# One stacked copy of k instead of two, 64 rows instead of 96 under the row maxima, and a written-out loop in an attention block kernel

## Chip, cores and metric

The kernel runs on one core of one Trainium2 chip. The metric is the device time of one execution in microseconds (us), the median of the runs taken. Lower is better.

## What is computed

`reference(x, txt, ...)` has three parts:

- **State space part.** For each of 64 channels `h`, a complex 64x64 matrix and a vector give a Krylov sequence of 512 vectors; its product with `C` (made from `x`) is a token block of shape (64, 64, 512): 64 batches, 64 tokens, 512 features.
- **Attention.** 77 text tokens are appended to the 64 tokens, so each batch has S = 141 tokens of 512 features. `h = h + attn(layernorm(h))`, with 32 query heads of 16 features in 8 groups; the 4 heads of a group share one k and one v head. Scores are `q.k/4`, softmax over 141 tokens, times v, then an output projection and a bias.
- **Feed-forward.** `h = h + layernorm(h) @ w.T + bias`, where `w` is a weight rounded to -1, 0 or 1 times its mean absolute value.

The output is `h`, shape (64, 141, 512), float32.

## The kernel before

**State space part** (`state_space_kernel`, lines 48 to 599): a first block, up to about 545 us, writes the 64 tokens of every batch to `kernel_tokens` in HBM. GpSimd also fills constants there, rows 64 to 95 of the stacks below among them (lines 235 to 239).

**Blocks part** (`blocks`, from line 720): two batches make a pair, 32 pairs. One *slot* is one pass through the four lists in `ORDER` (lines 643 to 678), one list for each of SyncE (SP, which issues all transfers), TensorE (PE), ScalarE (ACT), GpSimd (POOL) and VectorE (DVE). A word `S.2.1@0` is step S, part 2, batch 1 of the pair that is 0 after the slot's own; so one slot works on six pairs at once (`@-2` to `@3`). The order is written by hand; semaphores hold each step until its inputs are there. The list of TensorE, whole:

```
S.2.1@0 PV0.0.1@-1 Oa.2.0@-2 O.2.0@-2 E.15.1@-1 S.3.1@0 E.16.1@-1 V.0.0@1 E.17.1@-1 S.4.1@0 E.0.0@0 E.1.0@0 S.5.1@0
PV1a.0.1@-1 E.2.0@0 S.6.1@0 E.3.0@0 PV1b.0.1@-1 E.4.0@0 PV1.0.1@-1 E.5.0@0 V.1.0@1 E.6.0@0 S.7.1@0 E.7.0@0 S.8.1@0
T2.0.0@-2 E.8.0@0 E.9.0@0 T2.1.0@-2 E.10.0@0 F.0.0@-2 S.9.1@0 E.11.0@0 PV0a.0.0@0 F.1.0@-2 S.10.1@0 E.12.0@0 S.11.1@0
E.13.0@0 T1.0.0@2 T1.1.0@2 PV0b.0.0@0 S.12.1@0 E.14.0@0 S.13.1@0 T2.2.0@-2 T1.2.0@2 E.15.0@0 S.0.0@1 E.16.0@0 PV0.0.0@0
S.1.0@1 MT.0.1@0 E.17.0@0 QK.0.0@2 S.2.0@1 S.3.0@1 QK.1.0@2 E.0.1@0 S.4.0@1 E.1.1@0 S.5.0@1 QK.2.0@2 F.2.0@-2
PV1a.0.0@0 S.6.0@1 S.7.0@1 PV1b.0.0@0 S.8.0@1 QK.3.0@2 S.9.0@1 PV1.0.0@0 E.2.1@0 S.10.0@1 E.3.1@0 QK.4.0@2 S.11.0@1
E.4.1@0 Oa.0.0@-1 S.12.0@1 E.5.1@0 E.6.1@0 O.0.0@-1 S.13.0@1 E.7.1@0 E.8.1@0 Oa.1.0@-1 E.9.1@0 E.10.1@0 O.1.0@-1
S.0.1@1 E.11.1@0 S.1.1@1 E.12.1@0 MT.0.0@1 PV0a.0.1@0 E.13.1@0 E.14.1@0 PV0b.0.1@0
```

What the steps do, as far as the change or the reasoning touches them:

- **QK** (L899, 12 matmuls, 128 rows to 128 columns of the array, 282 columns streamed) and **V** (L917, 24 matmuls) project; **T1**, **T2** (L890, 8 each, 94 rows) transpose; **Oa/O** (L928, 6 each) and **F** (L938, 8) are output projection and feed-forward with 512 streamed columns.
- **SPILL** (L845) and **QKLOAD** (L846 to 858) on SP: q and k are written as two float16 pieces (high, low) to `stack_scratch` in HBM and read back stacked. `q_stack` rows 0 to 63 hold four blocks of 16 rows with the high and low piece of q in turn, the k stacks the high piece twice and then the low piece twice, so that one matmul over 64 rows gives all four products. Rows 64 and 65 of `q_stack` get the row maxima (two pieces) later; rows 66 to 95 are zero. `MROWS` is 96.
- **S** (L947 to 963): scores with queries on the partitions, for the maxima alone. Per batch 14 units: 11 "main" ones (0 to 10) of up to 3 matmuls of 128 queries (L962), 3 "rem" ones (11 to 13) of up to 12 matmuls onto 32 columns of the array each (L959) for the last 13 queries. `q_stack` is the stationary operand, `k_stack_max` (rows 64 to 95 zero) streams 141 columns. DVE takes the maximum of each unit (L1213); two PSUM banks alternate.
- **MP** (DVE), **MT** (PE, L968, 5 matmuls onto 16 columns), **MMOVE** (SP, L862): the maxima are split, transposed and written to rows 64 and 65 of `q_stack`.
- **E** (L971 to 993): transposed scores minus the maxima in one matmul over 96 rows with `k_stack_exp` stationary (L984), whose rows 64 and 65 hold -32768; units 0 and 1 are for the last 13 keys: four matmuls L989 and one L991 of 16 rows. ACT takes the exponential of each (L1051); two banks alternate.
- **PV..a/b** (L1008, L1012: 8 and 8 halves of 4 matmuls onto 32 columns each, float32) and **PV0/PV1** (L1017, L1019: two matmuls over 104 rows) sum with v and for the denominators.

`slots` (line 794) writes slots -3 to 3 out, then has a hardware loop (`Fori`) of 12 turns with two slots each (slots 4 to 27), then writes slots 28 to 33 out. In the loop the values waited for are computed from a register.

Of the kernel before, what the change touches and what calls it, by code (L numbers as in the profile page):

```python
# [7 lines left out]
F16 = mybir.dt.float16  # L8
# [5 lines left out]
P = 128  # L14
B, TK, TT, D = 64, 64, 77, 512
S = TK + TT
# [9 lines left out]
MROWS = 96  # L26
# [21 lines left out]
def state_space_kernel(nc, T, hk, c_t, a_t, b_t, log_dt, wq_t, bqk_t, bv_row, wo_t, b_out, wf_t, b_ffn):  # L48
# [8 lines left out]
    with ExitStack() as ctx:  # L57
# [71 lines left out]
        with nc.Block() as block:  # L129
# [52 lines left out]
            def _(pool):  # L182
# [51 lines left out]
                for par in range(2):  # L234
                    step(pool.memset(T.v_pad[par][:], 0.0))
                    step(pool.memset(T.qs[par][64:MROWS], 0.0))
                    step(pool.memset(T.ks_max[par][64:MROWS], 0.0))
                    step(pool.memset(T.ks_exp[par][64:MROWS], 0.0))
                    step(pool.memset(T.ks_exp[par][64:66], NEG))
                with pool.Fori(1, ITERS) as it:  # L240
                    build(it)

# [477 lines left out]
def blocks(nc, T, h_text, hk, out):  # L720
# [3 lines left out]
    with ExitStack() as ctx:  # L724
# [44 lines left out]
        q_hi = sem("qk_hi_ready")  # L769
        q_lo = sem("qk_lo_ready")  # L770
        spilled = [sem(f"stack_written{i}") for i in range(2)]
        stacked_exp = [sem(f"stack_exp_loaded{i}") for i in range(2)]
        stacked = [sem(f"stack_loaded{i}") for i in range(2)]
        written = sem("stack_write_seen")
        k_rem_ready = sem("k_rem_ready")
# [17 lines left out]

        def slots(eng, emit):

            turns = range((3 - REACH[0]) // 2, (PAIRS - REACH[1]) // 2)
            for i in range(-REACH[1], 2 * turns.start):
                emit(Pair(None, i))
            with eng.Fori(turns.start, turns.stop) as turn:
                emit(Pair(turn, 0))  # L800
                emit(Pair(turn, 1))
            for i in range(2 * turns.stop, PAIRS - REACH[0]):
                emit(Pair(None, i))

        def steps(engine, slot):
# [19 lines left out]
        with nc.Block() as block:  # L825
            @block.sync
            def _(sp):
                def emit(slot):
                    for kind, k, p, b in steps("SP", slot):
                        if kind == "LOAD":  # L830

                            if not p.first():
                                sp.wait_ge(lo_ready[1], p.at(NT))
                            for dst, src in h_parts(hx, p):
                                sp.dma_start(dst, src).then_inc(h_loaded, 16)
                        elif kind == "RELOAD":

                            if not p.first():
                                sp.wait_ge(taken["O"], p.at(NT))
                            for dst, src in h_parts(hr, p):  # L840
                                sp.dma_start(dst, src).then_inc(h_reloaded, 16)
                        elif kind == "SPILL":
                            sp.wait_ge(q_hi, p.at(R + 1, R + 1))
                            sp.wait_ge(q_lo, p.at(R + 1, R + 1))
                            sp.dma_start(scratch[p.par], qn[p.par][:]).then_inc(spilled[p.par], 16)  # L845
                        elif kind == "QKLOAD":  # L846

                            sp.wait_ge(spilled[p.par], p.half(16, 16))
                            sp.sem_inc(written, 1)
                            if not (p.turn is None and p.off < 2):  # L850
                                sp.wait_ge(e_done, p.at(2 * NEU, -2 * NEU))
                            src = scratch[p.par].rearrange("(g d) l c -> l d g c", g=G)
                            for j in range(4):
                                rows = slice(HD * j, HD * j + HD)
                                sp.dma_start(T.qs[p.par][rows, :, :], src[j % 2, :, :, 0:QC]).then_inc(stacked[p.par], 16)
                                sp.dma_start(T.ks_max[p.par][rows, :, :], src[j // 2, :, :, QC:]).then_inc(stacked[p.par], 16)
                            for j in range(4):
                                sp.dma_start(T.ks_exp[p.par][HD * j:HD * j + HD, :, :], src[j // 2, :, :, QC:]).then_inc(stacked_exp[p.par], 16)
                        elif kind == "MMOVE":
                            sp.wait_ge(taken["MT"], p.at(2, b + 1))  # L860
                            for piece in range(2):
                                sp.dma_start(T.qs[p.par][64 + piece:65 + piece, :, R * S * b:R * S * (b + 1)],  # L862
                                             mt[G * piece:G * piece + G].rearrange("g r t -> g (r t)")).then_inc(m_stacked, 16)
                        elif kind == "STORE":
                            sp.wait_ge(taken["F"], p.at(NT, k + 1))
                            dst = out.rearrange("(q b) t d -> q (b t) d", b=2)[bass.ds(p.at(1), 1)]
                            for a, z in STORE_RUNS:
                                sp.dma_start(dst[:, TILE * k + a:TILE * k + z, :].rearrange("q t d -> t q d"), h2[a:z, k:k + 1, :]).then_inc(out_stored[k], 16)
# [6 lines left out]
            def _(pe):  # L875
# [6 lines left out]
                def emit(slot):  # L882
                    for kind, k, p, b in steps("PE", slot):
# [58 lines left out]
                        elif kind == "S":  # L942
# [2 lines left out]
                            if not (p.first() and b == 0 and k < 2):  # L945
                                pe.wait_ge(s_max, p.at(2 * NSU, NSU * b + k - 1))
                            what, tiles = S_UNITS[k]  # L947
                            ks = T.ks_max[p.par]
                            for j, tile in enumerate(tiles):
                                if what == "main":  # L950
                                    r, g = tile
                                    lhs = T.qs[p.par][0:MROWS, g, R * S * b + S * r:R * S * b + S * r + P]
                                    dst = psc[k % 2][:, S * j:S * j + S]
                                else:

                                    g = tile
                                    for r in range(R):
                                        z = R * S * b + S * (r + 1)
                                        ins = pe.matmul(psc[k % 2][32 * r:32 * r + 32, S * j:S * j + S], T.qs[p.par][0:MROWS, g, z - 32:z],  # L959
                                                        ks[0:MROWS, g, S * b:S * b + S], start=True, stop=True)  # L960
                                    continue
                                ins = pe.matmul(dst, lhs, ks[0:MROWS, g, S * b:S * b + S], start=True, stop=True)  # L962
                            ins.then_inc(s_done, 1)
                        elif kind == "MT":
                            pe.wait_ge(mp_step, p.at(4, 2 * b + 2))
# [4 lines left out]
                        elif kind == "E":  # L970
                            h, g = E_UNITS[k]  # L971
                            if k == 0:

                                pe.wait_ge(taken["MT"], p.at(2, b + 1))
                                pe.wait_ge(k_rem_ready, p.at(2, b + 1))
                            if k == 2 and b == 0:
                                pe.wait_ge(stacked_exp[p.par], p.half(16 * 4, 16 * 4))
                            if k == 2:
                                pe.wait_ge(m_stacked, p.at(64, 32 * b + 32))
                            if not (p.first() and b == 0 and k < 2):  # L980
                                pe.wait_ge(e_exp, p.at(2 * NEU, NEU * b + k - 1))
                            c0 = R * S * b + 2 * S * h
                            if g < G:
                                ins = pe.matmul(pst[k % 2][:, 0:2 * S], T.ks_exp[p.par][0:MROWS, g, S * b:S * b + P],  # L984
                                                T.qs[p.par][0:MROWS, g, c0:c0 + 2 * S], start=True, stop=True)
                            else:
                                dst = pst[k % 2][0:G * REM, 0:2 * S]
# [268 lines left out]
def fusion_kernel(nc, c_t, txt, a_t, b_t, log_dt, wq_t, bqk_t, bv_row, wo_t, b_out, wf_t, b_ffn, out):  # L1256
    hk = nc.dram_tensor("kernel_tokens", (B, TK, D), F32).ap()
    with ExitStack() as ctx:
# [21 lines left out]
        T.f_qkv, T.f_out = sb("f_qkv", [P, 1], F32), sb("f_out", [P, 1], F32)  # L1280
        T.f_exp, T.f_ffn = sb("f_exp", [P, 1], F32), sb("f_ffn", [P, 1], F32)
        T.qs = [sb(f"q_stack{i}", [MROWS, G, 2 * R * S], F16) for i in range(2)]
        T.ks_max = [sb(f"k_stack_max{i}", [MROWS, G, 2 * S], F16) for i in range(2)]
        T.ks_exp = [sb(f"k_stack_exp{i}", [MROWS, G, 2 * S], F16) for i in range(2)]
        T.v_pad = [sb(f"v_pad{i}", [P, 2, 2, P], F32) for i in range(2)]
        state_space_kernel(nc, T, hk, c_t, a_t, b_t, log_dt, wq_t, bqk_t, bv_row, wo_t, b_out, wf_t, b_ffn)
        blocks(nc, T, txt, hk, out)
# [36 lines left out]
```

## Time and profile before

| | us |
|---|---|
| timed runs | 2407.56, 2423.70, 2422.14; median 2422.14 |
| the profiled execution's own time | 2384.28 |
| its span, first to last instruction | 2382.5 |
| granted TensorE clock, mean over the span | 0.975 of full |
| TensorE busy | 2235.3 (94%) |
| VectorE busy | 1687.6 (71%) |
| ScalarE busy | 987.9 (41%) |
| GpSimd busy | 826.7 (35%) |

Busy time is the union of the instructions' times. Matmuls overlap: one takes 227 ns from start to end, while the next may start 62 ns after it, so a busy TensorE says little, and starts have to be compared. "PE" is TensorE's matmuls, "PEld" its weight loads, "issue" a time in which the engine waited for nothing that the profile shows. The profiled execution is 1.6% below the median of the timed ones.

### The profile page before, as it was taken

To read this page: it belongs to the slowest core of one execution; us is meant where nothing else is said; L and a number is where in the kernel's file an instruction comes from. 1 tells how busy PE (TensorE), PEld (TensorE's weight loads), DVE (VectorE), ACT (ScalarE), POOL (GpSimd) and SP (SyncE) were. 2 spreads that over 40 slices of the span, in tenths; PEclk is the share of its full clock that TensorE was granted. 3 is DMA by queue.
4 is the path that set the end of the run, shared out by engine and by line. 5 is a ranking of instruction groups with operands and counts; after the bars stand their busy time and mean duration, and the time that the engine had idled before them with its cause. 6 is when DMAs were issued, how large, how long until landed. Compare 5 with 4: busy or idle time off the path is not lost.

```text
span 2382.5 us, 61756 instructions
## 1 busy us (share of the span) xinstructions
PE 2235.3 (94%) x21792; PEld 1611.7 (68%) x21792; DVE 1687.6 (71%) x3704; ACT 987.9 (41%) x2026; POOL 826.7 (35%) x933
## 2 busy tenths in 40 slices
PE   6999999994799999999999999999999999999997
PEld 6999999993566665656666666666666656666654
DVE  5444444462688787878788887878787878788774
ACT  2333333332355444444444444444444444444441
POOL 6000000002234443434443444444344434444434
PEclk8999999997899999999999999999999999999999
DMA  3110011103445454444444444545444444444431
GB/s 100 32 27 23 13 30 31 31 18 69 73 77 87 76 92 75 86 71 75 73 72 73 88 73 73 84 78 86 82 88 73 72 73 72 76 85 73 76 54 33
DMA packets 119899, 157.33 MB, mean 66 GB/s; under 512 B 22480, under 2 KB 70736, under 8 KB 119568
## 3 DMA queue, kind: packets, MB, share of 16 engines
q1 hardware_dynamic: 119696, 154.24, 36.5%
q8 instruction: 174, 2.85, 0.5%
q14 instruction: 29, 0.24, 0.0%
HBM read 103.03 MB, written 49.97 MB: 64 GB/s over the span
## 4 chain that ended last, share of the span: by engine, by line
PE 70%; issue 2%; DVE 2%; DMA 1%; SPq 0%; ACT 0%; POOL 0%; DVEq 0%; ACTq 0%
PE p_gen L928 11%; PE p_gen L899 10%; PE p_gen L938 7%; PE p_scores_t L984 6%; PE p_scores L962 6%; PE p_attn_out L1008 6%; PE p_row_sums L1012 5%; PE p_gen L917 3%; PE p_gen L890 3%; PE p_row_sums L1017 3%; PE p_scores_t L989 3%; PE p_attn_out L1019 3%; PE p_scores L959 2%; PE p_scores_t L991 1%; DMA k_stack_max<-stack_scratch 1%
## 5 line engine op out<-in xcount | busy, mean ns | idle before, releaser
L1051 ACT ACTIVATE probs_t<-p_scores_t,f_exp 128x282 f32<-128x282 f32 (+1 forms) x1152 | 536.5, 494 | 733.4 <-PE p_scores_t L984 635.1
L1213 DVE TENSOR_REDUCE row_max<-p_scores 128x3 f32<-128x423 f32 (+1 forms) x896 | 493.5, 567 | 167.0 <-PE p_scores L962 100.6
L928 PE MATMUL p_gen<-wo_t,attn_out_t 128*94 128x512 f16 x1152 | 279.3, 384 | 0.0
L962 PE MATMUL p_scores<-k_stack_max,q_stack 96*128 96x141 f16 x2048 | 232.5, 227 | 48.6 <-issue 31.2
L984 PE MATMUL p_scores_t<-q_stack,k_stack_exp 96*128 96x282 f16 x1024 | 272.5, 288 | 3.8 <-ACT probs_t L1051 2.3
L899 PE MATMUL p_gen<-normed_t,wq_t 128*128 128x282 f16 x1920 | 261.8, 286 | 1.5 <-ACT qk_f L1034 0.8
L962 PEld LDWEIGHTS p_scores<-k_stack_max,q_stack 96*128 96x128 f16 x2048 | 158.4, 99 | 148.8 <-issue 60.0
L1097 POOL TENSOR_TENSOR qk_pieces<-qk_f,qk_pieces 128x282 f16<-128x282 f32 x160 | 113.7, 710 | 335.1 <-DVE qk_pieces L1176 335.0
L1080 POOL TENSOR_TENSOR normed_pieces<-h_rows,normed_pieces 94x512 f16<-94x512 f32 x96 | 111.4, 1161 | 328.7 <-ACT normed_pieces L1058 328.6
L899 PEld LDWEIGHTS p_gen<-normed_t,wq_t 128*128 128x128 f16 x1920 | 184.6, 98 | 44.3 <-issue 1.0
L928 PEld LDWEIGHTS p_gen<-wo_t,attn_out_t 128*94 128x94 f16 x1152 | 143.0, 124 | 90.0 <-issue 6.0
L1034 ACT ACTIVATE qk_f<-p_gen,bq,f_qkv 128x282 f32<-128x282 f32 x160 | 93.8, 586 | 234.3 <-PE p_gen L899 234.3
L938 PE MATMUL p_gen<-wf_t,normed_t 128*94 128x512 f16 x768 | 185.3, 385 | 2.1 <-DVE normed_t L1161 2.1
L1088 POOL TENSOR_TENSOR h_again<-h_again,bo 94x512 f32<-94x512 f32 x96 | 122.2, 1274 | 171.2 <-DMA h_again<-in_txt 171.2
L1012 PE MATMUL p_row_sums<-probs_t,ones_half 128*32 128x282 f32 x2048 | 179.3, 404 | 1.8 <-issue 1.5
L346 PE MATMUL s_pq<-step_krylov,step_t 128*128 128x129 f32 (+6 forms) x896 | 179.7, 295 | 0.0
L1008 PE MATMUL p_attn_out<-probs_t,v_pad 128*32 128x282 f32 x2048 | 178.2, 416 | 1.2 <-ACT probs_t L1051 1.2
L984 PEld LDWEIGHTS p_scores_t<-q_stack,k_stack_exp 96*128 96x128 f16 x1024 | 92.6, 98 | 93.4 <-ACT probs_t L1051 29.3
L345 PE MATMUL s_pa<-step_t,step_krylov 128*128 128x128 f32 x768 | 153.5, 283 | 0.0
L513 DVE COPY step_krylov<-s_pq 128x512 f32<-128x512 f32 x112 | 77.5, 692 | 99.8 <-PE s_pq L346 99.3
L1235 DVE RECIPROCAL row_sum_inv<-p_row_sums 128x94 f32<-128x94 f32 x128 | 94.7, 740 | 75.4 <-PE p_attn_out L1019 75.3
L203 POOL TENSOR_TENSOR a_raw<-a_raw,half_steps 128x512 f32<-128x512 f32 x16 | 16.8, 1048 | 374.0 <-DVE half_steps L371 370.0
(163 smaller groups left out, 4268.6 us busy)
## 6 DMA issues: line engine op xcount, KB each, us to landing
q_stack<-stack_scratch SPq DMA_DIRECT2D x128, 282.0 KB, 8.1
stack_scratch<-qk_pieces SPq DMA_DIRECT2D x32, 705.0 KB, 3.4
out_h<-h_after_attention SPq DMA_DIRECT2D x96, 160.0 KB
k_stack_max<-stack_scratch SPq DMA_DIRECT2D x128, 70.5 KB, 9.1
k_stack_exp<-stack_scratch SPq DMA_DIRECT2D x128, 70.5 KB, 11.7
kernel_tokens<-k_out SPq DMA_DIRECT2D x32, 256.0 KB, 3.7
h_rows<-kernel_tokens SPq DMA_DIRECT2D x32, 128.0 KB
h_rows<-in_txt SPq DMA_DIRECT2D x32, 128.0 KB
```

The costliest lines, as they stand in the source:

```text
L345: pe.matmul(pa[c][:, h, :], nx[c][:, h, 0:P], dt_[c][:, h, :], start=True, stop=True)
L346: ins = pe.matmul(pq[c][:, h, 0:P + n], dt_[c][:, h, :], nx[c][:, h, 0:P + n], start=True, stop=True)
L899: ins = pe.matmul(gen[bank_of(kind, k)][:, 0:2 * S], T.wq[:, lw, f, k, :], xt[1][:, lx, f, :], start=(n == 0), stop=(n == 3 * KB - 1))
L928: ins = pe.matmul(gen[bank_of("O", k)][0:TILE, :], ot[p.par][:, lo_, r, TILE * k:TILE * k + TILE], T.wo[:, lw, r, :], start=(r == 0 and n ...
L938: ins = pe.matmul(gen[bank_of(kind, k)][0:TILE, :], xt[2][:, lx, f, TILE * k:TILE * k + TILE], T.wf[:, f, :], start=(n == 0), stop=(n == 2 ...
L962: ins = pe.matmul(dst, lhs, ks[0:MROWS, g, S * b:S * b + S], start=True, stop=True)
L984: ins = pe.matmul(pst[k % 2][:, 0:2 * S], T.ks_exp[p.par][0:MROWS, g, S * b:S * b + P], T.qs[p.par][0:MROWS, g, c0:c0 + 2 * S], start=True ...
L1008: pe.matmul(pso[rows, 0:2 * S], T.v_pad[p.par][:, b, parity, rows], pt[b][:, 2 * q + parity, cols], start=(parity == 0), stop=False, skip_ ...
L1012: pe.matmul(psd[rows, 0:2 * S], T.ones_half[:, parity, :], pt[b][:, 2 * q + parity, cols], start=(parity == 0), stop=False, skip_group_che ...
L1051: act.activation(pt[b][0:rows, g, 2 * S * h:2 * S * h + 2 * S], pst[k % 2][0:rows, 0:2 * S], ACT.Exp, scale=T.f_exp[0:rows, 0:1]).then_inc ...
L1088: pool.tensor_tensor(hr[:, k, :], hr[:, k, :], T.bo[0:TILE], ALU.add).then_inc(bias_added[1], 1)
L1213: dve.tensor_reduce(mx[:].rearrange("p r g -> p (r g)")[:, j0:j0 + n], psc[k % 2][:, 0:S * n].rearrange("p (j t) -> p j t", j=n), AX.X, AL ...
```

## The change

One `k_stack` per parity replaces `k_stack_max` and `k_stack_exp`; its rows 64 and 65 hold -32768, rows 66 to 95 zero. S reads rows 0 to 63 of both operands, E still 96. QKLOAD has 8 transfers instead of 12, and the wait for the second copy's semaphore goes. `slots` no longer has the hardware loop: all 37 slots are written out, and all values waited for are constants. The lists in `ORDER` stay.

```diff
                     step(pool.memset(T.qs[par][64:MROWS], 0.0))
-                    step(pool.memset(T.ks_max[par][64:MROWS], 0.0))
-                    step(pool.memset(T.ks_exp[par][64:MROWS], 0.0))
-                    step(pool.memset(T.ks_exp[par][64:66], NEG))
+                    step(pool.memset(T.ks[par][64:MROWS], 0.0))
+                    step(pool.memset(T.ks[par][64:66], NEG))
...
-            turns = range((3 - REACH[0]) // 2, (PAIRS - REACH[1]) // 2)
-            for i in range(-REACH[1], 2 * turns.start):
-                emit(Pair(None, i))
-            with eng.Fori(turns.start, turns.stop) as turn:
-                emit(Pair(turn, 0))
-                emit(Pair(turn, 1))
-            for i in range(2 * turns.stop, PAIRS - REACH[0]):
+            for i in range(-REACH[1], PAIRS - REACH[0]):
                 emit(Pair(None, i))
...
                                 sp.dma_start(T.qs[p.par][rows, :, :], src[j % 2, :, :, 0:QC]).then_inc(stacked[p.par], 16)
-                                sp.dma_start(T.ks_max[p.par][rows, :, :], src[j // 2, :, :, QC:]).then_inc(stacked[p.par], 16)
-                            for j in range(4):
-                                sp.dma_start(T.ks_exp[p.par][HD * j:HD * j + HD, :, :], src[j // 2, :, :, QC:]).then_inc(stacked_exp[p.par], 16)
+                                sp.dma_start(T.ks[p.par][rows, :, :], src[j // 2, :, :, QC:]).then_inc(stacked[p.par], 16)
...
-                            ks = T.ks_max[p.par]
+                            ks = T.ks[p.par]
                             for j, tile in enumerate(tiles):
                                 if what == "main":
                                     r, g = tile
-                                    lhs = T.qs[p.par][0:MROWS, g, R * S * b + S * r:R * S * b + S * r + P]
+                                    lhs = T.qs[p.par][0:4 * HD, g, R * S * b + S * r:R * S * b + S * r + P]
...
-                                        ins = pe.matmul(psc[k % 2][32 * r:32 * r + 32, S * j:S * j + S], T.qs[p.par][0:MROWS, g, z - 32:z],
-                                                        ks[0:MROWS, g, S * b:S * b + S], start=True, stop=True)
+                                        ins = pe.matmul(psc[k % 2][32 * r:32 * r + 32, S * j:S * j + S], T.qs[p.par][0:4 * HD, g, z - 32:z],
+                                                        ks[0:4 * HD, g, S * b:S * b + S], start=True, stop=True)
                                     continue
-                                ins = pe.matmul(dst, lhs, ks[0:MROWS, g, S * b:S * b + S], start=True, stop=True)
+                                ins = pe.matmul(dst, lhs, ks[0:4 * HD, g, S * b:S * b + S], start=True, stop=True)
...
-                            if k == 2 and b == 0:
-                                pe.wait_ge(stacked_exp[p.par], p.half(16 * 4, 16 * 4))
...
-                                ins = pe.matmul(pst[k % 2][:, 0:2 * S], T.ks_exp[p.par][0:MROWS, g, S * b:S * b + P],
+                                ins = pe.matmul(pst[k % 2][:, 0:2 * S], T.ks[p.par][0:MROWS, g, S * b:S * b + P],
                                                 T.qs[p.par][0:MROWS, g, c0:c0 + 2 * S], start=True, stop=True)
```

## Rows read from the trace of the kernel before

**Rows 1.** The page: busy time of the engines.
```profile
PE 2235.3 (94%) x21792; PEld 1611.7 (68%) x21792; DVE 1687.6 (71%) x3704; ACT 987.9 (41%) x2026; POOL 826.7 (35%) x933
```
**Rows 2.** The page: the chain that ended last, shares by engine.
```profile
PE 70%; issue 2%; DVE 2%; DMA 1%; SPq 0%; ACT 0%; POOL 0%; DVEq 0%; ACTq 0%
```
**Rows 3.** The waits (engine, line, releaser: us in total, times, longest).
```profile
ACT probs_t L1051 <- PE p_scores_t L984: 635.1, 506, 9.9
...
PE p_scores L962 <- issue: 31.2, 11, 3.2
```
**Rows 4.** TensorE's timeline (start us, length us) at a loop turn's end.
```profile
1151.77 0.66 PE L1012 MATMUL p_row_sums<-probs_t,ones_half 128*32 128x282 f32 x8
1155.07 0.44 PE L962 MATMUL p_scores<-k_stack_max,q_stack 96*128 96x141 f16 x3 [2.65 <-issue]
```
**Rows 5.** The chain: the first output projection of slots 2 to 4.
```profile
708.31 2.59 PE p_gen L928 x12
...
761.07 2.59 PE p_gen L928 x12
...
783.68 2.86 issue
...
818.52 2.59 PE p_gen L928 x12
```
**Rows 6.** The chain: the same of slots 12 to 14.
```profile
1266.99 2.59 PE p_gen L928 x12
...
1319.84 2.59 PE p_gen L928 x12
...
1376.32 2.59 PE p_gen L928 x12
```
**Rows 7.** The chain: the same of slots 28 and 30.
```profile
2145.46 2.59 PE p_gen L928 x12
...
2251.68 2.59 PE p_gen L928 x12
```
**Rows 8.** The page's DMA queues: packets, MB, share of 16 engines.
```profile
q8 instruction: 174, 2.85, 0.5%
q14 instruction: 29, 0.24, 0.0%
```
**Rows 9.** TensorE's timeline: S between L984, L989 and the 16-row L991.
```profile
1162.44 0.35 PE L962 MATMUL p_scores<-k_stack_max,q_stack 96*128 96x141 f16 x3
1162.62 0.64 PE L989 MATMUL p_scores_t<-qk_pieces,k_rem 128*104 128x282 f16 x4
1163.20 0.32 PE L991 MATMUL p_scores_t<-row_max_t,rem_select 16*104 16x282 f16 x1
1163.44 0.68 PE L989 MATMUL p_scores_t<-qk_pieces,k_rem 128*104 128x282 f16 x4
1164.06 0.32 PE L991 MATMUL p_scores_t<-row_max_t,rem_select 16*104 16x282 f16 x1
1164.31 0.36 PE L962 MATMUL p_scores<-k_stack_max,q_stack 96*128 96x141 f16 x3
```
**Rows 10.** TensorE's timeline: S and E in turn, then the 16-column L968.
```profile
1206.44 0.35 PE L962 MATMUL p_scores<-k_stack_max,q_stack 96*128 96x141 f16 x3
1206.63 0.28 PE L984 MATMUL p_scores_t<-q_stack,k_stack_exp 96*128 96x282 f16 x1
1206.84 0.39 PE L968 MATMUL p_gen<-ident,row_max_pieces 128*16 128x128 f16 x4
```
**Rows 11.** Groups by shape (x count | busy, mean ns | idle before).
```profile
L984 PE MATMUL p_scores_t<-q_stack,k_stack_exp 96*128 96x282 f16 x1024 | 272.5, 288 | 3.8 <-ACT probs_t L1051 2.3
L962 PE MATMUL p_scores<-k_stack_max,q_stack 96*128 96x141 f16 x2048 | 232.5, 227 | 48.6 <-issue 31.2 <-DMA k_stack_max<-stack_scratch 13.4 <-DVE row_max L1213 4.0
```
**Rows 12.** SP's timeline: issuing the loads of the second copy.
```profile
1166.42 1.86 SPq L858 DMA_DIRECT2D k_stack_exp<-stack_scratch  x4
```
**Rows 13.** The chain at the start of the blocks part.
```profile
588.93 11.26 DMA k_stack_max<-stack_scratch
```

More of the change, by code:

```diff
@@ L771, in blocks @@
         spilled = [sem(f"stack_written{i}") for i in range(2)]
-        stacked_exp = [sem(f"stack_exp_loaded{i}") for i in range(2)]
         stacked = [sem(f"stack_loaded{i}") for i in range(2)]
@@ L1282, in fusion_kernel @@
         T.qs = [sb(f"q_stack{i}", [MROWS, G, 2 * R * S], F16) for i in range(2)]
-        T.ks_max = [sb(f"k_stack_max{i}", [MROWS, G, 2 * S], F16) for i in range(2)]
-        T.ks_exp = [sb(f"k_stack_exp{i}", [MROWS, G, 2 * S], F16) for i in range(2)]
+        T.ks = [sb(f"k_stack{i}", [MROWS, G, 2 * S], F16) for i in range(2)]
         T.v_pad = [sb(f"v_pad{i}", [P, 2, 2, P], F32) for i in range(2)]
```

## The prediction

> **What bounds the kernel now.** First the busy times: TensorE at 94% with VectorE next at 71% [rows 1]. Then the chain that ended last: 70% of the span is TensorE's own, and no other engine has more than 2% of it [rows 2]. Then the waits: the long ones are ScalarE waiting for TensorE (635 us), not the other way; the one on TensorE that counts is 31.2 us in 11 pieces before L962, and nothing that the profile shows ends it ("issue") [rows 3]. So a change of TensorE's time counts nearly in full, and I look at starts of matmuls, since a busy engine tells nothing of gaps between overlapping ones.
>
> The 11 pieces are the 11 backward branches of a loop of 12 turns. L1012 stops at 1152.43 (1151.77 + 0.66) and L962 goes on at 1155.07 [rows 4]. The slots say what each costs: slot 12 lasts 1319.84 - 1266.99 = 52.85 us, slot 13, which ends in a branch, 56.48 [rows 6]. The written-out slots without a stall last as long as slot 12: slot 2 takes 52.76 [rows 5], slots 28 and 29 together 106.22, which is 53.1 each [rows 7]. So registers instead of constants in the waits cost TensorE nothing.
>
> **The loop written out.** The 24 slots of the loop run from 818.52 to 2145.46, 1326.9 us [rows 5, 7]. At 52.8 each they would take 1267.2, so 59.7 us are lost: some 3.6 at each of 11 branches (56.48 - 52.85), 39 in all, and 21 elsewhere. But written-out code isn't free of stalls. Slot 3 lasts 57.45 us with an "issue" piece of 2.86 in the middle of a run of transposes, where no wait stands [rows 5]. I read both as TensorE waiting for its instructions. The instruction queue q8 moved 2.85 MB in 174 blocks of 16 KB [rows 8], which is 65 bytes for each of TensorE's 21792 matmuls and as many weight loads [rows 1]; the other engines ran far fewer instructions, and the loop's code was run twelve times, so it seems to be fetched anew at each turn. Then taking the branches away leaves the number of fetches about where it is. The four full written-out slots lose 52.76 + 57.45 + 106.22 - 4 x 52.8 = 5.2 us [rows 5, 7], 1.3 each; over 24 slots that is 31 us. The gain is 59.7 - 31 = 28 us. Its bounds: 59 (every slot like slot 2) and a loss of 52 (every slot like slot 3, 24 x 4.65 = 112 against 59.7). The other engines' code, which has its own queue with 29 packets in the whole run [rows 8], has to be fetched all along as well; slots 2, 3, 28 and 29 are written out for them too, so the 1.3 us hold that.
>
> By the Trainium skill ("Runtime: NRT & Kernel Launch", Instruction fetch mechanics) a taken branch breaks a strictly sequential prefetch, while crossing a block of 256 instructions in straight code is mostly hidden. The branch agrees with the gap of 2.65 us in rows 4; by the second half of the rule the gain would be all 59 us (the whole then 2447), and the 2.86 us in slot 3 speak against that.
>
> **64 rows under S.** Fewer rows don't shorten a matmul: three L962 start 62 ns apart, since L989 starts 0.18 us after the first of three [rows 9], and 141 columns at 2.4 GHz are 59 ns. No gain there. What may cost is the change of shape. Where 96, 104 and 128 rows alternate over the full width, there is no pause: L962 to L984 takes 1206.63 - 1206.44 = 0.19 for three [rows 10]. Where the rows drop to 16 there is one. The last of four L989 starts at about 1163.26 - 0.285 = 1162.98 (its end less its length); L991 should follow 0.12 later and comes at 1163.20, 0.22 later: a pause of 0.10. Back from 16 rows it is 1163.44 - 1163.20 = 0.24, a pause of 0.12 to 0.13, and 0.25 to L962 [rows 9]. A change to few columns costs the same: L984 to L968 takes 0.21 instead of 0.12, 0.09 more [rows 10]. So the array pauses some 93 ns when the class of the shape changes. The classes seem to be 128 (94 to 128 rows) and something smaller for 16; 64 rows stand nowhere in this trace. Bounds for one change to or from 64 rows: 0 (as between 96 and 128) and 0.13 us (out of 16 rows). A gain is excluded, as S uses the same rows 0 to 63 each time and E needs them too. I take 0.093: 64 rows fill exactly half of the array, as 16 columns fit in a part of it, while 94 or more don't fit in half.
>
> The Trainium skill has this as a rule ("TensorEngine Tiling (Array Packing)", Tiling Modes): 64x128 is a mode of its own, and changing the mode, not just the tile, drains the engine. It gives no price; rows 9 and 10 do.
>
> How often: I walk TensorE's list once around and count neighbours that are in one class now and would not be. Into a 64-row unit: from E eight times, F two, QK two, O one, PV1 one, and once from PV1a to a "rem" unit (both 32 columns wide now): 15. Out of one: to E nine times, to its 104-column units two, QK three, PV0 and PV1 two, T1 one: 17. Where S meets L991, L968, L1008 or L1012, or main meets rem, there is a pause already. So 32 new pauses per slot, 3.0 us at 0.093, and 32 slots' worth of pairs: **+95 us**. With 0.13 on the 17 ways out it would be 115. What could hide it: TensorE idling for ScalarE before L984 comes to 3.8 us in all, for VectorE before L962 to 4.0 [rows 11]; no cover. ScalarE and VectorE only get more room.
>
> **One copy of k.** Four issues go, 1.86 us of SP's queue per pair [rows 12]. Behind them stand RELOAD, LOAD, two STOREs and the second MMOVE; the first MMOVE is ahead of QKLOAD. TensorE's only idle time for a transfer at S is 13.4 us for the k stack, at the start, and at E there is none worth a row [rows 11], so 0. At the start the first load of the k stack takes 11.26 us on the chain [rows 13], but it is issued ahead of the removed ones, so they can hold it back by sharing the engines alone: 0 to 2 us, twice; I take 1 in all. The wait removed has the other copy's, now waited for by S, long behind it: 0. S and E of one pair read the same k, and the next load waits for all E of two pairs before, as now: no new wait. Two fewer fills on GpSimd lie beside the state space part, whose chain is TensorE: 0.
>
> **Sum.** 95 - 28 - 1 = +66 us on the profiled execution's 2384.3: 2450. The timed runs stand higher, median 2422.1, by 38 us. I can't see where those are. Some may be longer stalls at branches, which would go; I keep 28 of the 38 and get 2384 + 28 + 66 = **2478 us**, 2.3% slower than the median.
>
> **Rivals**, each from 2384 + 28 = 2412:
> - *No pause at 64 rows.* The engine treats 64 as it treats 96, and only the branches go: 2412 - 29 = 2383, 1.6% faster. For it: 94, 96, 104 and 128 rows mix freely [rows 9, 10]. Against: 16 rows don't. It decides from the point at which the 1024 pauses (32 slots of 32) cost less than the 29 us gained, 0.028 us each.
> - *A cheap pause and clean code.* 0.045 each (46 us) and the full 59 of the loop: 2412 + 46 - 60 = 2398; with either one alone it is 2430 or 2447. This group is "no change", around 2415.
> - *Straight code starves.* Each slot loses 4.65 as slot 3 did [rows 5], on top of the pauses: 2412 + 95 + 52 = 2559. Without pauses it would still be 2464. Against it: slots 2 and 29 lose nothing.
>
> **Numbers.** Forecast 0.70; no pause 0.14; cheap pause 0.10; starving 0.06. About 1% is what a measurement of this kernel can tell from no change; the three timed runs before spread by 0.7%. Faster by over 1% (below 2398): most of the first rival, 0.12. Within 1% (to 2446): the rest of it, the second, and the forecast's edge, 0.14. Slower: 0.74. The range goes from 2390 (just above the first rival) to 2530 (pauses of 0.13 on the ways out, +20, and written-out slots that gain nothing, +28); the forecast's own is 2445 to 2520.
>
> **What would show it.** Right: L984 to L962 starts 0.21 us apart instead of 0.12, and three L962 to L984 0.28 instead of 0.19; slots of 55.8 us and more; no "issue" gaps every second slot, but single ones of 1 to 3 us at places without a wait; q8 near 170 blocks, q14 several times its 29 packets; VectorE and ScalarE at the same busy time. Wrong: slots of 52.8 (no pause), or slots mostly over 58 with gaps inside groups (fetching).

## The result, and the profile after

The changed kernel takes 2423.3 us in the median (2416.0 to 2428.1, 42 runs) where the kernel before takes 2407.5 (2380.4 to 2429.9, 42 runs): a ratio of 1.0081, 95% interval 1.0068 to 1.0094. It is slower by 0.8%, some 19 us. The forecast of 2478 us is 2.3% above the 2422.1 of the three runs then known and 2.9% above the 2407.5 of all 42. The changed kernel's profiled execution takes 2427.8 us, with a span of 2425.8; for that one I had said 2450, which is 66 us above the kernel before, and it is 43.

The page after, against [rows 1] and [rows 8]:

```profile
span 2425.8 us, 55081 instructions
...
PE 2321.4 (96%) x21792; PEld 1583.2 (65%) x21792; DVE 1699.1 (70%) x3704; ACT 1001.8 (41%) x2026; POOL 820.9 (34%) x931
...
q8 instruction: 149, 2.44, 0.5%
q14 instruction: 71, 0.58, 0.1%
```

The same 21792 matmuls, and TensorE busier: 2321 us for 2235. The other engines' busy times hardly move. TensorE's instructions come in 149 blocks instead of 174 (the register arithmetic of the waits is gone), the other engines' in 71 instead of 29.

TensorE's timeline (start us, length us) at the place of [rows 10]:

```profile
1217.87 0.36 PE L952 MATMUL p_scores<-k_stack,q_stack 64*128 64x141 f16 x3
1218.16 0.29 PE L972 MATMUL p_scores_t<-q_stack,k_stack 96*128 96x282 f16 x1
1218.39 0.36 PE L952 MATMUL p_scores<-k_stack,q_stack 64*128 64x141 f16 x3
1218.68 0.29 PE L972 MATMUL p_scores_t<-q_stack,k_stack 96*128 96x282 f16 x1
1218.90 0.39 PE L958 MATMUL p_gen<-ident,row_max_pieces 128*16 128x128 f16 x4
```

Three S and the step to E take 0.29 us instead of 0.19; from E to the next S it is 0.23 where no pause would be 0.12. So the pause is there both ways. Note that busy time doesn't tell it from work: matmuls overlap, and a pause of 0.1 us lies under the end of the one before.

The chain after, with the first output projection of slots 27 to 30 (compare [rows 5 to 7]):

```profile
2121.86 2.59 PE p_gen L918 x12
...
2178.04 2.59 PE p_gen L918 x12
2234.20 2.59 PE p_gen L918 x12
2290.37 2.59 PE p_gen L918 x12
```

56.18, 56.16 and 56.17 us. All 28 slots from the second on are between 56.16 and 56.19; from the first of these starts (717.5) to 2290.2 it is 1572.7 us for 28 slots, where the kernel before took 1543.4. **Not one slot has a stall.** That is what I had wrong: 28 x (56.17 - 52.85) = 93 us of pauses came in, and all of the 1543.4 - 28 x 52.85 = 64 us of stalls went. The granted clock of this stretch is whole too (start and end, length, busy times of the engines, then the granted TensorE clock, DMA share, GB/s):

```profile
717.51:2290.20 1572.69, 1568.94 (x15401) 938.47 (x15400) 1250.05 (x2706) 718.89 (x1483) 657.62 (x755) 1.00 0.40 71
```

The rest of the 43.3 us between the two spans is 9.4 before slot 2 and 4.6 behind slot 29. The 4.6 are pauses: behind slot 29 w96 below takes 131.0 us and w64two, with 64 rows, 135.5. Of the 9.4, 3.2 lie ahead of the first score matmul, where there is no pause; what makes up the rest isn't shown.

### The profile page after: what moved, and what is told of

It reads as the page before. It is cut to its first block, busy times and chain, and to the rows that moved or that the text cites. A ratio compares the mean times of both kernels' runs of the same rounds, so it can differ in the third digit from the quotient of the medians.

```text
span 2425.8 us, 55081 instructions
## 1 busy us (share of the span) xinstructions
PE 2321.4 (96%) x21792; PEld 1583.2 (65%) x21792; DVE 1699.1 (70%) x3704; ACT 1001.8 (41%) x2026; POOL 820.9 (34%) x931
## 2 busy tenths in 40 slices
DMA packets 101484, 148.01 MB, mean 61 GB/s; under 512 B 20432, under 2 KB 52304, under 8 KB 101136
## 4 chain that ended last, share of the span: by engine, by line
PE 73%; DVE 1%; ACT 1%; DMA 1%; issue 1%; SPq 0%; POOL 0%; DVEq 0%; ACTq 0%
PE p_gen L918 10%; PE p_gen L889 10%; PE p_scores L952 8%; PE p_scores_t L972 8%; PE p_gen L928 7%; PE p_attn_out L996 6%; PE p_row_sums L1000 5%; PE p_gen L907 4%; PE p_scores_t L977 3%; PE p_row_sums L1005 3%; PE p_gen L880 2%; PE p_attn_out L1007 2%; PE p_scores L949 2%; PE p_scores_t L979 1%; PE p_gen L958 1%; ACT probs_t L1039 1%
## 5 line engine op out<-in xcount | busy, mean ns | idle before, releaser
L1039 ACT ACTIVATE probs_t<-p_scores_t,f_exp 128x282 f32<-128x282 f32 (+1 forms) x1152 | 551.6, 495 | 749.6 <-PE p_scores_t L972 631.2
L972 PE MATMUL p_scores_t<-q_stack,k_stack 96*128 96x282 f16 x1024 | 271.8, 291 | 6.6 <-ACT probs_t L1039 2.1
L918 PE MATMUL p_gen<-wo_t,attn_out_t 128*94 128x512 f16 x1152 | 274.3, 379 | 0.0
L952 PE MATMUL p_scores<-k_stack,q_stack 64*128 64x141 f16 x2048 | 237.8, 227 | 15.9 <-DMA k_stack<-stack_scratch 12.4
L952 PEld LDWEIGHTS p_scores<-k_stack,q_stack 64*128 64x128 f16 x2048 | 120.2, 95 | 185.5 <-issue 126.5
L972 PEld LDWEIGHTS p_scores_t<-q_stack,k_stack 96*128 96x128 f16 x1024 | 91.0, 97 | 125.7 <-issue 28.8
L1000 PE MATMUL p_row_sums<-probs_t,ones_half 128*32 128x282 f32 x2048 | 170.5, 401 | 0.0
```

The costliest lines, as they stand in the source:

```text
L918: ins = pe.matmul(gen[bank_of("O", k)][0:TILE, :], ot[p.par][:, lo_, r, TILE * k:TILE * k + TILE], T.wo[:, lw, r, :], start=(r == 0 and n ...
L952: ins = pe.matmul(dst, lhs, ks[0:4 * HD, g, S * b:S * b + S], start=True, stop=True)
L972: ins = pe.matmul(pst[k % 2][:, 0:2 * S], T.ks[p.par][0:MROWS, g, S * b:S * b + P], T.qs[p.par][0:MROWS, g, c0:c0 + 2 * S], start=True, st ...
L1000: pe.matmul(psd[rows, 0:2 * S], T.ones_half[:, parity, :], pt[b][:, 2 * q + parity, cols], start=(parity == 0), stop=False, skip_group_che ...
L1039: act.activation(pt[b][0:rows, g, 2 * S * h:2 * S * h + 2 * S], pst[k % 2][0:rows, 0:2 * S], ACT.Exp, scale=T.f_exp[0:rows, 0:1]).then_inc ...
```

## The experiments

All but the last compare two copies of k with one, the loop with written-out slots, and the rows under S. "Slots" are the times from one first output projection to the next in the profiled execution, "stalls" their sum over slots 2 to 29 above the clean slot. The last two columns say what the stalls are made of. "Idle" is the sum of TensorE's gaps of over 0.15 us. "Clock" is what the low clock costs: half of the time in which TensorE was busy while the granted clock was at 1.2 instead of 2.4 GHz. Up to 7 us are neither.

| kernel | slots | rows | copies | median us | ratio to before (95%) | clean slot | stalls | idle | clock |
|---|---|---|---|---|---|---|---|---|---|
| before | loop | 96 | 2 | 2407.5 | 1 | 52.85 | 64 | 43 | 14 |
| w96 | written | 96 | 2 | 2346.8 | 0.9767 (0.9713 to 0.9822) | 52.77 | 34 | 20 | 11 |
| w66 | written | 66 | 2 | 2350.9 | 0.9789 (0.9733 to 0.9845) | 52.79 | 28 | 17 | 9 |
| loop64 | loop | 64, main units | 2 | 2493.3 | 1.0389 (1.0323 to 1.0455) | 56.08 | 72 | 42 | 25 |
| w64two | written | 64 | 2 | 2429.2 | 1.0116 (1.0062 to 1.0169) | 56.17 | 15 | 6 | 8 |
| changed | written | 64 | 1 | 2423.3 | 1.0081 (1.0068 to 1.0094) | 56.17 | 0 | 0 | 0 |
| half64 | written | 66 and 64 | 1 | 2383.3 | 0.9897 (0.9839 to 0.9955) | 54.89 | 1 | 1 | 0 |
| one66 | written | 66 | 1 | 2330.7 | 0.9688 (0.9644 to 0.9732) | 52.79 | 10 | 6 | 0 |
| late96 | written | 96 | 2, later | 2327.6 | 0.9668 (0.9612 to 0.9724) | 52.76 | 13 | 7 | 2 |

The first four (w96, w66, loop64, w64two) were timed beside one another, and one66, half64 and late96 in a second group. The kernel before had a median of 2403.3 us beside the first and 2411.4 beside the second, so a difference across the groups is less sure, by some us, than one within a group.

### w96: the loop alone

```diff
-            for i in range(-REACH[1], 2 * turns.start):
-                emit(Pair(None, i))
-            with eng.Fori(turns.start, turns.stop) as turn:
-                emit(Pair(turn, 0))
-                emit(Pair(turn, 1))
-            for i in range(2 * turns.stop, PAIRS - REACH[0]):
+            for i in range(-REACH[1], PAIRS - REACH[0]):
                 emit(Pair(None, i))
```

> Only the loop written out; two copies of k and 96 rows under S, as before. Theory 1 (the changed kernel's two effects just add: 32 pauses of 0.104 us per slot, 106 us in all, against the loop's stalls): every slot is 52.8 us, none has a gap without a wait, and the time is 106 us below the changed kernel, some 2318 us. Theory 2 (straight code starves at the old pace, as slot 3 of the kernel before did, and it is the pauses that give the fetching its time): slots between 52.8 and 57.5 with gaps of 1 to 3 us, on average 1.3 us too long, 2350 to 2360 us.

2346.8 us beside 2403.3 of the kernel before in the same comparison: 56 us less. TensorE's timeline in slot 8:

```profile
1052.43 0.26 PE L884 MATMUL p_gen<-ident,normed_pieces 94*128 94x94 f16 x2
1055.72 0.76 PE L884 MATMUL p_gen<-ident,normed_pieces 94*128 94x94 f16 x14 [3.04 <-issue]
```

Two of sixteen transposes, which stand in one step with no wait between them, then 3.04 us of nothing, as in slot 3 before [rows 5]. Between slots 2 and 30 there are nine gaps of over 0.9 us in this trace, and a block on TensorE's instruction queue starts at each, from 2.1 us before to 0.4 us after the engine falls idle. The block itself takes 1.2 to 1.6 us, and TensorE goes on 1.3 to 1.6 us after its end, at every one of the nine. So the length of a gap is set by when its block starts.

Idle time isn't all of a stall. Two slots with nearly the same gap (the gaps, the slots, and 3.4 us behind the first gap):

```profile
1166.18 1.24 PE L1013 MATMUL p_attn_out<-probs_t,v_rem 104*128 104x282 f32 x2 [1.60 <-issue]
1140.67:1196.87 56.20, 54.57 (x552) 34.91 (x551) 44.46 (x97) 25.21 (x53) 23.58 (x28) 0.97 0.46 77
1166.30:1169.70 3.40, 3.40 (x16) 2.04 (x17) 1.76 (x4) 0.50 (x1) 2.43 (x3) 0.50 0.46 138
```

```profile
1433.77 0.24 PE L884 MATMUL p_gen<-ident,normed_pieces 94*128 94x94 f16 x2 [1.65 <-issue]
1409.20:1463.78 54.58, 52.91 (x552) 34.30 (x551) 44.46 (x97) 25.21 (x53) 23.58 (x28) 1.00 0.46 79
```

The first slot is 3.43 us too long, the second 1.81. Behind the first gap the granted clock was 0.50 for 3.4 us (1.2 instead of 2.4 GHz) with TensorE busy all through, which costs 1.7 us; behind the second it stayed whole. The same holds for the slot with 3.04 us: it is 4.76 too long, 3.04 of gap and 1.7 of clock. In the kernel before, slot 3 is 4.7 us too long with a gap of 2.86 [rows 5] and again 3.4 us at half clock. The prediction read all of that as waiting for instructions.

Over the 28 slots the stalls are 1511.7 - 28 x 52.77 = 34 us, 1.2 each. So theory 2 holds for this kernel: straight code at this pace starves now and then, at the rate that I had read from slots 2, 3, 28 and 29. But in the changed kernel it doesn't.

### loop64: the rows alone

```diff
-                                    lhs = T.qs[p.par][0:MROWS, g, R * S * b + S * r:R * S * b + S * r + P]
+                                    lhs = T.qs[p.par][0:64, g, R * S * b + S * r:R * S * b + S * r + P]
...
-                                ins = pe.matmul(dst, lhs, ks[0:MROWS, g, S * b:S * b + S], start=True, stop=True)
+                                ins = pe.matmul(dst, lhs, ks[0:64, g, S * b:S * b + S], start=True, stop=True)
```

> Only the rows: the main units of S (L962) over 64 rows, the units onto 32 columns still over 96, the loop and both copies as before. 31 new pauses per slot. Theory 1: slots without a branch 52.85 + 31 x 0.104 = 56.1 us, those with one some 3.6 more, and 100 to 105 us above the kernel before, near 2510 us. Rival (the loop's stalls and the pauses share time: a TensorE that pauses lets the branch's fetch go ahead): the gap at the branch shrinks well below 3 us, and the time is nearer 2470.

2493.3 us, 90 more than before in the timed runs; the spans of the profiled executions differ by 111 (2493.1 and 2382.5). The slots without a stall are few here (2 and 27 to 29) and last 56.08 us, 3.23 above 52.85 and 3.31 above the 52.77 of written-out slots with 96 rows: 0.104 to 0.107 for each of 31 pauses, as expected. All others are at 56.83 or more. The gaps at the branches haven't shrunk (the waits after; compare [rows 3]):

```profile
PE p_scores L962 <- issue: 31.2, 11, 3.1
```

31.2 us in 11 pieces, the same to the tenth. The rival is wrong for the branches. The stalls don't shrink in the loop but grow, 72 us for 64, and the growth is in the clock (25 for 14). That the timed difference is 90, below both the 103 expected and the profiles' 111, lies within what timed runs of a kernel with the loop spread by (these four from 2486 to 2506).

### w66: is it 64, or any change?

```diff
-                                    lhs = T.qs[p.par][0:MROWS, g, R * S * b + S * r:R * S * b + S * r + P]
+                                    lhs = T.qs[p.par][0:66, g, R * S * b + S * r:R * S * b + S * r + P]
```

and the same in the three other operands of S, on top of w96.

> Written out, two copies, S over 66 rows instead of 96 (rows 64 and 65 of that copy of k are zero). Theory 1 (the pause belongs to a class of at most 64 rows): no new pauses, the same slots and time as with 96 rows, near 2318. Rival (any change of the number of rows, or reading fewer rows, costs): pauses of 0.09 us between 66 and 96 rows, slots of 56.1 us, near 2423.

TensorE's timeline, at the place of [rows 10]:

```profile
1194.37 0.35 PE L956 MATMUL p_scores<-k_stack_max,q_stack 66*128 66x141 f16 x3
1194.56 0.28 PE L978 MATMUL p_scores_t<-q_stack,k_stack_exp 96*128 96x282 f16 x1
1194.68 0.35 PE L956 MATMUL p_scores<-k_stack_max,q_stack 66*128 66x141 f16 x3
```

0.19 and 0.12 us again, no pause, and 2350.9 us, the time of w96 within its spread. Two rows more than 64 and the whole cost is gone. The Trainium skill ("TensorEngine Tiling (Array Packing)", Tiling Modes) has 64x128 as a mode of its own and a drain on a change of mode; w66 and w64two agree, and price it.

### w64two: rows and loop, with both copies

```diff
-                                    lhs = T.qs[p.par][0:MROWS, g, R * S * b + S * r:R * S * b + S * r + P]
+                                    lhs = T.qs[p.par][0:64, g, R * S * b + S * r:R * S * b + S * r + P]
```

and the same in the other operands of S, on top of w96.

> The changed kernel but with two copies of k loaded, as before (written out, 64 rows). Theory 1 (the second copy cost nothing): slots of 56.17 us and the changed kernel's time within 3 us, 2423. Rival (the 18 MB less of transfers are what keeps the straight code free of stalls): gaps of 1 to 3 us return in some slots and the time is 2440 or more.

2429.2 us. The rows cost 2429.2 - 2346.8 = 82 us in written-out code (spans: 2431.1 - 2348.9 = 82). The slots are 3.40 us longer, 95 us over 28, but the stalls are 15 us instead of 34. The chain in slot 8, where w96 lost 3.04 us:

```profile
1048.35 2.59 PE p_gen L922 x12
...
1072.17 1.91 issue
...
1109.68 2.59 PE p_gen L922 x12
```

1.91 us of idle time are left of it. This slot itself is no shorter for that: it lasts 61.33 us, 5.16 too long, since the granted clock is at 0.50 for 6.8 us behind the gap. Fewer and shorter gaps over all the slots make the difference (idle 6 us for 20, clock 8 for 11). TensorE's stream has the same instructions in w96, in this kernel and in the changed one (21792 matmuls and weight loads, 1070 semaphore instructions each), so the same blocks end at the same places. What differs is TensorE's pace, and then the transfers. Both matter: a slower pace more than halves the stalls, and without the second copy they are gone in the changed kernel. (The pages have 157.33 MB moved before and 148.01 after the change, 9.3 less, not the 18 of the expectation.) The time falls by 6 us for that copy (ratios 1.0116 and 1.0081, whose intervals touch; the profiles show it better: slots 2 to 29 take 1587.4 and 1572.7 us; but the spans differ by 5.3 only, as the changed kernel comes to slot 2 9.2 us later, which isn't explained).

### one66: one copy without the pauses

One copy as in the changed kernel, but the maxima and the -32768 stand two rows further on, so that S can read 66 rows, the last two of them zero.

```diff
-                    step(pool.memset(T.ks[par][64:66], NEG))
+                    step(pool.memset(T.ks[par][64:68], NEG))
+                    step(pool.memset(T.ks[par][64:66], 0.0))
...
-                                sp.dma_start(T.qs[p.par][64 + piece:65 + piece, :, R * S * b:R * S * (b + 1)],
+                                sp.dma_start(T.qs[p.par][66 + piece:67 + piece, :, R * S * b:R * S * (b + 1)],
...
-                                    lhs = T.qs[p.par][0:4 * HD, g, R * S * b + S * r:R * S * b + S * r + P]
+                                    lhs = T.qs[p.par][0:66, g, R * S * b + S * r:R * S * b + S * r + P]
```

> One copy of k as in the changed kernel, written out, but the row maxima and the -32768 stand in rows 66 and 67, rows 64 and 65 are zero in both operands, S reads 66 rows: no change of shape class and 8 loads instead of 12. Theory 1 (pauses depend on the class alone; the second copy's transfers delay the fetching of instructions): slots of 52.8 us, fewer and shorter gaps than the 33 us of the written-out kernel with two copies, between 2315 and 2340 us. Theory 2 (it was the pauses that gave the fetching its time, and the transfers matter little): the same gaps as with two copies, 2345 to 2350 us.

2330.7 us, ratio 0.9688 (0.9644 to 0.9732): 3.8% faster than the changed kernel and 3.1% than the one before. The chain shows two slots of 52.80 us without a stall, as most are:

```profile
1399.45 2.59 PE p_gen L919 x12
...
1452.25 2.59 PE p_gen L919 x12
...
1505.05 2.59 PE p_gen L919 x12
```

The stalls are 10 us where w66 has 28, with the same instructions but four loads fewer per pair. So the removed copy does take stalls away without any pauses to help. It isn't all: 10 us stay, and with the pauses 0.

### half64: the price by dose

On top of one66, S of batch 1 reads 64 rows, S of batch 0 66:

```diff
-                                    lhs = T.qs[p.par][0:66, g, R * S * b + S * r:R * S * b + S * r + P]
+                                    lhs = T.qs[p.par][0:(64 if b else 66), g, R * S * b + S * r:R * S * b + S * r + P]
```

and the same in the other operands.

> The same kernel, but S of each pair's batch 1 reads 64 rows and S of batch 0 66. Walking TensorE's list this way gives 20 new pauses per slot instead of 32. If the price is per change of class (0.104 us): slots of 52.8 + 2.1 = 54.9 us where nothing else stalls, and 32 x 2.1 = 67 us above the kernel with 66 rows throughout, less what the fetching gains from the slower pace. If the price were per 64-row matmul (half of them): 54.5 us and 53 us. If only the first change in a slot cost: 52.8.

The chain:

```profile
1427.23 2.59 PE p_gen L919 x12
...
1482.12 2.59 PE p_gen L919 x12
```

54.89 us: 2.10 above 52.79, which is 20 times 0.105. The changed kernel's 56.17 is 3.38 above it, 32 times 0.106. The price goes by the number of changes of class, not by the matmuls of 64 rows (54.5 us by that). The time is 2383.3, 53 us above one66: 67 us of pauses, less the 9 of stalls that the slower pace takes away (10 in one66, 1 here), make 58, and the spans of the profiled executions differ by 57.7; the timed difference is 5 less, within what timed runs of one kernel differ by.

### late96: the number of transfers, or their place?

```diff
-        SPILL.0.0@2 STORE.2.0@-2 MMOVE.0.0@1 QKLOAD.0.0@2 RELOAD.0.0@0 LOAD.0.0@4 STORE.0.0@-1 STORE.1.0@-1 MMOVE.0.1@1
+        SPILL.0.0@2 STORE.2.0@-2 MMOVE.0.0@1 QKLOAD.0.0@2 RELOAD.0.0@0 LOAD.0.0@4 STORE.0.0@-1 STORE.1.0@-1 QKLATE.0.0@2 MMOVE.0.1@1
...
+                        elif kind == "QKLATE":
+                            src = scratch[p.par].rearrange("(g d) l c -> l d g c", g=G)
                             for j in range(4):
                                 sp.dma_start(T.ks_exp[p.par][HD * j:HD * j + HD, :, :], src[j // 2, :, :, QC:]).then_inc(stacked_exp[p.par], 16)
```

on top of w96.

> Written out, 96 rows, two copies; the four loads of the second copy are moved on SP's queue from behind the first copy's to behind the second STORE, some 12 us later. If it is the pile of transfers just ahead of slot time 21 us that delays the fetch there (loads of the stacks, h_again and h_rows one behind the other), the gaps in the transposes shrink or go, 2325 to 2335 us. If it is the mere number of transfers, the gaps stay, 2345 to 2350.

2327.6 us with all twelve loads, 19 us below w96. The chain in slot 8:

```profile
1025.03 2.59 PE p_gen L924 x12
...
1047.30 1.45 issue
...
1081.08 2.59 PE p_gen L924 x12
```

The gap of 3.04 us has become 1.45, the stalls 13 us instead of 34. The move was larger than the expectation says: the four issues stand 8 us behind the start of the slot's output projection in w96 and 26 here, 18 later and not 12; the loads of `h_again` come 2 us earlier. So with the same amount moved, the place of the transfers decides. The block at this gap takes as long in both (1.28 and 1.26 us), but it starts 22.6 us into the slot in w96 and 21.1 here. That it waits there behind data transfers is how I read it; no trace shows what held it. The second copy cost 16 to 20 us in its old place, where I had looked only for someone who waits for its data.

### loop4: fewer branches

```diff
-            with eng.Fori(turns.start, turns.stop) as turn:
-                emit(Pair(turn, 0))
-                emit(Pair(turn, 1))
+            with eng.Fori(turns.start // 2, turns.stop // 2) as quad:
+                for off in range(4):
+                    emit(Pair(quad * 2, off))
```

> The kernel before with the loop turned 6 times over four slots instead of 12 times over two: 5 branches instead of 11, everything else the same. The profiled kernel before lost 3.6 us at each branch; its timed runs beside the written-out kernel (57 us for 11 branches) say 5.2 each. At 3.6 plus the gaps of straight code the timed gain is 10 to 20 us; at 5.2 it is 25 to 32 us, in proportion to the branches. If entering the loop or the registers cost, and not the branches, it is 0.

Slower, not faster: 2439.4 us, ratio 1.0124 (1.0100 to 1.0147). The chain around a branch, then ScalarE's timeline there, then the page's instruction queues:

```profile
1502.29 4.28 issue
...
1521.01 10.97 issue
```

```profile
1520.52 0.49 ACT L1051 ACTIVATE probs_t<-p_scores_t,f_exp 128x282 f32<-128x282 f32 x1
1532.15 0.62 ACT L1058 CAST normed_pieces<-normed 94x512 f16<-94x512 f32 x1 [11.14 <-issue]
```

```profile
q8 instruction: 167, 2.74, 0.5%
q14 instruction: 126, 1.03, 0.2%
```

TensorE's gap is 4.3 us, and 19 us later ScalarE stands still for 11.1 us at its own branch, with TensorE behind it. In the loop of two slots ScalarE executes 245 instructions in a turn and no block is fetched on the other engines' queue in the steady turns; with four slots it executes 485, and that queue has 126 packets instead of 29. A block on it starts at 1529.7, 8.7 us after ScalarE stopped, and takes 0.8; ScalarE goes on 1.5 us after its end. Why it starts so late isn't shown. The clock takes its share as well: over slots 2 to 29 it is at 1.2 GHz for 119.5 us, where the kernel before has 27.3, and some 35 us of the stalls are its cost, for 14 (idle 90 for 43). The price of a branch isn't a constant of the kernel: it is what must be fetched behind it, on each engine, and what the clock does then.

## Why the prediction was wrong

**What bounds the kernel**: right. TensorE's starts set the slot in every run.

**64 rows under S**: right in mechanism and count. The pauses come at 64 rows and not at 66 (w66), by the number of changes (half64: 20, changed kernel: 32). The price is 0.104 to 0.106 us, not 0.093: 3.3 to 3.4 us over 32. [rows 9, 10] gave 0.09 to 0.13, and I took the lower, which left some 11 to 13 of 106 to 108 us out. What a run shows for it is 82 (written out) to 90 us (in the loop).

**The loop written out** is the step that failed. "The gain is 59.7 - 31 = 28 us." The 31 us were right for the kernel from which they were read (w96 loses 1.2 us per slot, I had said 1.3). They were wrong for the changed kernel, whose written-out slots lose nothing. I added three terms as if they were independent. But how long TensorE waits for a block depends on its pace and on the transfers, and both other parts of the change move it: the pauses take 19 us of stalls away (w96 against w64two), the missing copy the other 15. In timed runs the written-out loop is worth 56 us with 96 rows and 2493.3 - 2429.2 = 64 with 64, not 28. The stalls also had a second part that I had no term for: behind many gaps the granted clock falls to 1.2 GHz for 3.4 or 6.8 us. In the kernel before that is 14 of the 64 us. Every gap that is avoided can save it too, and in the changed kernel nothing of it is left between slots 2 and 30. The rival that straight code starves added the stalls on top of the pauses; the runs have fewer of them with the pauses.

**One copy of k**: I took 1 us, since nobody waits for its data late. Measured: 6 us with the pauses, some 20 without (w66 against one66, late96 against w96). The step asked only who waits for the transfer, not what waits behind it; what did was TensorE's next block of instructions.

**The base.** I kept 28 of the 38 us between the profiled and the timed runs of the kernel before and put them on the changed kernel, for which no row spoke. The median of the kernel before over 42 runs is 2407.5, so the difference was 23. The changed kernel's profiled execution lies 4 us above its median, so none of this belonged on it: of the 55 us by which 2478 was too high, 32 are this and 22 are the sum (2450 against 2427.8). The timed runs of the kernel before spread over 49 us, those of the changed one, as many, over 12, and those of the other written-out kernels (four to six each) over 13 at most. Much of the spread before is the clock. In 27 of the timed executions of the kernel before, the median granted clock is 0.970 where the profiled one had 0.975; 2388.4 us went with 0.975 and 2419.6 with 0.968. Half a per cent of clock is 12 us by itself, about half of the 23. In the profiles the written-out loop gains 34 us (2382.5 to 2348.9), in the timed runs 56.

The sum by the runs: 82 for the rows, -56 for the loop, -6 for the copy, 20 in all, against 19 by the ratio; I had 95, -28 and -1. The profiled executions say the same: 43 us between the spans where I had 66. 64 us of stalls went where I had 29 (28 for the loop, 1 for the copy), 35 more; the pauses with what changed ahead of slot 2 and behind slot 29 came to 107 (93 + 9.4 + 4.6) where I had 95, 12 more. The two medians then lie closer together than the spans, by 16 to 19 us where the spans differ by 43, because of the two kernels only the one before runs longer in its timed executions than in its profiled one.

## What to carry to other kernels

Before a matmul is cut to fewer rows, look which side of 64 it falls and what its neighbours in the instruction order are: two rows of zeros kept (66 instead of 64) saved some 80 us here. A gap on TensorE inside a step without a wait was a fetch of instructions in these kernels; its size depends on the pace and on what other transfers are queued at that moment, so it can't be added up with the price of a change that moves either. Look at the granted clock behind a gap as well: it can cost as much again. And a term read from a profiled execution needs a base from one; what stands between profiled and timed runs of the old kernel need not come along to the new one. To get rid of a transfer is worth a look even if nobody waits for its data, and to move it may do as well.

## What was not expected of the hardware

- The cost of a change of class at 64 rows, 0.104 us, is within 0.02 of that for 16 columns, and it is the same (0.105 and 0.106) with 20 and with 32 changes in a slot.
- ScalarE at a branch whose target had to be fetched stood still for 11.1 us, four times TensorE's 2.65 at the same kind of place.
- Moving four transfers of 70 KB per pair by some 18 us on the issuing queue changed the time by 19 us, with the same work.
- Of two gaps of 1.60 and 1.65 us in w96, one was followed by 3.4 us at 1.2 GHz and the other by none.

**What stays open.** About half of the 23 us by which the timed runs of the kernel before lie above its profiled one goes with a lower granted clock; the rest isn't shown, since there is one profile of it. That the gaps in straight code are fetches rests on their place inside a step without a wait, on the block that starts there and whose end TensorE follows by 1.3 to 1.6 us each time in w96, and on their answer to pace and transfers; no run took the fetches away. What makes a block start late isn't shown, nor why the clock falls behind one gap and not behind another.
